# Spectral tower with token layers: unit 0's back product moved ahead of the second x product, and the top-2 picks made with match and replace

### What does this kernel compute?

```python
for i in range(4):                              # h: 16 x 32 x 64 x 64
    x1 = irfft2(mix(rfft2(h), fw[i]))           # 12 x 24 modes kept
    x1 = relu(conv1x1(x1, w1_w[i], w1_b[i]))
    h = h + conv1x1(x1, w2_w[i], w2_b[i])
h = conv1x1(relu(conv1x1(h, q1_w, q1_b)), q2_w, q2_b)
h = h + retention(layernorm(h))
# first mixture: weights are the softmax itself at the two best
probs = softmax(xf @ gate_w + gate_b); v, i = top_k(probs, 2)
cw = zeros((N, 8)).at[rows, i].add(v)
h = h + sum_e(cw[:, e] * (gelu(xf @ W1[e] + b1[e]) @ W2[e] + b2[e]))
h = h + relu_attention(layernorm(h))
# second mixture: the two are divided by their sum
rw, re = top_k(softmax(tokens @ router_w.T), 2); rw = rw / max(rw.sum(), 1e-12)
out = tokens + sum_e(combine[:, e] * expert_e(tokens))
```

### What does the change do?

In layers 0 to 2 each of the three engines' lists takes unit 0 ahead of x product 1: TensorE the back product, ScalarE its high split, VectorE its low split. The order of everything else stays. In both mixtures `pick` no longer compares with the second largest and counts ties by three shifted sums: the two largest logits are copied into an eight-wide key filled up with -3.4e38, four `match_replace` operations overwrite the first match of each key in a row of 16 logits (eight of them filler), and an element is picked where the row was changed. The softmax steps after the tanh stay, each now with a wait of its own.

```diff
@@ the buffers
+    t.logits, t.left = (sb(n, [128, TILES, 2 * E]) for n in ("logits", "logits_left"))
+    t.two = sb("two_largest", [128, TILES, E])
+    t.gate = t.logits[:, :, 0:E]
@@ TensorE; ScalarE has the same with r_high_part and t_high_part, VectorE with r_low_part and t_low_part
                     if l < L - 1:
-                        t_product(l, 1)
                         for p in range(OG // 2):
                             for n in (2 * p, 2 * p + 1):
                                 u_product(l, n)
+                                if n == 0:
+                                    t_product(l, 1)
                             if p + 2 < OG // 2:
                                 t_product(l, p + 2)
@@ VectorE, last layer
-                            for x in t.ties:
-                                last = V.memset(x[:], 0.0)
-                            last.then_inc(ts["memset"], 1)
+                            V.memset(t.logits[:], LOWEST)
+                            V.memset(t.two[:], LOWEST).then_inc(ts["memset"], 1)
@@ VectorE, pick
-                    V.tensor_tensor(tie, t.gate, second, ALU.is_equal)
-                    gate_step(V.tensor_tensor(t.picked, t.gate, second, ALU.is_gt))
-                    V.tensor_reduce(t.row_max, t.picked, X_AXIS, ALU.add)
-                    gate_step(V.tensor_tensor(sum_a, tie, shifted(t.ties[0], 1), ALU.add))
+                    gate_step(V.tensor_copy(t.two[:, :, 0:2], t.top[:, :, 0:2]))
+                    for k in range(TILES):
+                        last = V.match_replace(t.left[:, k], t.two[:, k], t.logits[:, k], LOWEST)
+                    gate_step(last)
                     dve.wait_ge(ts["tanh"], n + 1)
-                    V.tensor_scalar(t.rest, t.prob, -1.0, 1.0, ALU.mult, ALU.add)
-                    gate_step(V.tensor_tensor(sum_b, sum_a, shifted(t.ties[1], 2), ALU.add))
-                    V.reciprocal(t.rest, t.rest)
-                    gate_step(V.tensor_tensor(sum_a, sum_b, shifted(t.ties[2], 4), ALU.add))
-                    V.scalar_tensor_tensor(t.prob, t.prob, 1.0, t.rest, ALU.add, ALU.mult)
-                    gate_step(V.tensor_tensor(sum_a, sum_a, wide(t.row_max), ALU.add))
-                    V.tensor_tensor(t.prob, t.prob, t.prob, ALU.mult)
-                    gate_step(V.scalar_tensor_tensor(tie, sum_a, 2.0, tie, ALU.is_le, ALU.mult))
-                    V.tensor_tensor(t.prob, t.prob, t.prob, ALU.mult)
-                    gate_step(V.tensor_tensor(t.picked, t.picked, tie, ALU.add))
+                    gate_step(V.tensor_scalar(t.rest, t.prob, -1.0, 1.0, ALU.mult, ALU.add))
+                    V.tensor_tensor(t.picked, t.gate, t.left[:, :, 0:E], ALU.not_equal)
+                    gate_step(V.reciprocal(t.rest, t.rest))
+                    gate_step(V.scalar_tensor_tensor(t.prob, t.prob, 1.0, t.rest, ALU.add, ALU.mult))
+                    gate_step(V.tensor_tensor(t.prob, t.prob, t.prob, ALU.mult))
+                    gate_step(V.tensor_tensor(t.prob, t.prob, t.prob, ALU.mult))
```

More of the change, by code:

```diff
@@ L39 @@
 POWER = 4
-PAD, HID = 4, 4
+HID = 4
+LOWEST = -3.4e38
 RING, Y_RING = 3, 4
@@ L260, in allocate @@
     t.var_eps, t.rstd, t.row_max, t.row_sum, t.inv_var = (view(TILES) for _ in range(5))
-    t.gate, t.prob, t.rest, t.top, t.picked, t.wgt = (view(TILES * E).rearrange("p (t e) -> p t e", e=E) for _ in range(6))
+    t.prob, t.rest, t.top, t.picked, t.wgt = (view(TILES * E).rearrange("p (t e) -> p t e", e=E) for _ in range(5))
     area, used = t.p[:].rearrange("p a b c -> p (a b c)"), [0]
@@ L264, in allocate @@
     t.g_full = [t.p[:].rearrange("p a b c -> p (a b c)")[:, n * BQ * 96:(n + 1) * BQ * 96].rearrange("p (n o) -> p n o", o=O4) for n in range(GP)]
-    t.ties = [sb(f"ties{i}", [128, TILES, PAD + E]) for i in range(3)]
+    t.logits, t.left = (sb(n, [128, TILES, 2 * E]) for n in ("logits", "logits_left"))
+    t.two = sb("two_largest", [128, TILES, E])
+    t.gate = t.logits[:, :, 0:E]
     t.minus_half, t.warm = sb("minus_half", [128, ST]), sb("warm", [128, 1])
@@ L1157, in _ @@
                     if l < L - 1:
-                        t_high_part(l, 1)
                         for p in range(OG // 2):
@@ L1161, in _ @@
                                 r_high_part(n)
+                                if n == 0:
+                                    t_high_part(l, 1)
                             if p + 2 < OG // 2:
@@ L1312, in _ @@
                     if l < L - 1:
-                        t_low_part(l, 1)
                         for p in range(OG // 2):
@@ L1316, in _ @@
                                 r_low_part(n)
+                                if n == 0:
+                                    t_low_part(l, 1)
                             if p + 2 < OG // 2:
@@ L1439, in pick @@
                 def pick(n):
-                    second = t.top[:, :, 1:2].broadcast_to((128, TILES, E))
-                    tie, sum_a, sum_b = (x[:, :, PAD:] for x in t.ties)
-                    shifted = lambda x, back: x[:, :, PAD - back:PAD - back + E]
-                    V.tensor_tensor(tie, t.gate, second, ALU.is_equal)
-                    gate_step(V.tensor_tensor(t.picked, t.gate, second, ALU.is_gt))
-                    V.tensor_reduce(t.row_max, t.picked, X_AXIS, ALU.add)
-                    gate_step(V.tensor_tensor(sum_a, tie, shifted(t.ties[0], 1), ALU.add))
-                    dve.wait_ge(ts["tanh"], n + 1)
-                    V.tensor_scalar(t.rest, t.prob, -1.0, 1.0, ALU.mult, ALU.add)
-                    gate_step(V.tensor_tensor(sum_b, sum_a, shifted(t.ties[1], 2), ALU.add))
-                    V.reciprocal(t.rest, t.rest)
-                    gate_step(V.tensor_tensor(sum_a, sum_b, shifted(t.ties[2], 4), ALU.add))
-                    V.scalar_tensor_tensor(t.prob, t.prob, 1.0, t.rest, ALU.add, ALU.mult)
-                    gate_step(V.tensor_tensor(sum_a, sum_a, wide(t.row_max), ALU.add))
-                    V.tensor_tensor(t.prob, t.prob, t.prob, ALU.mult)
-                    gate_step(V.scalar_tensor_tensor(tie, sum_a, 2.0, tie, ALU.is_le, ALU.mult))
-                    V.tensor_tensor(t.prob, t.prob, t.prob, ALU.mult)
-                    gate_step(V.tensor_tensor(t.picked, t.picked, tie, ALU.add))
+                    gate_step(V.tensor_copy(t.two[:, :, 0:2], t.top[:, :, 0:2]))
+                    for k in range(TILES):
+                        last = V.match_replace(t.left[:, k], t.two[:, k], t.logits[:, k], LOWEST)
+                    gate_step(last)
+                    dve.wait_ge(ts["tanh"], n + 1)
+                    gate_step(V.tensor_scalar(t.rest, t.prob, -1.0, 1.0, ALU.mult, ALU.add))
[4 more added lines that the diff above has]
+                    gate_step(V.tensor_tensor(t.prob, t.prob, t.prob, ALU.mult))
                 def weights(n):
```

### Where does the old version spend its time?

One profiled execution on the slowest core, in us unless ns is written; L12 is line 12 of the kernel. 1 busy time (PEld: TensorE's weight loads), 2 busy tenths in 40 slices (PEclk: granted clock), 3 DMA queues, 4 the chain that ended last, 5 costly groups with the idle time before them and its releaser, 6 DMA issues.

```text
span 217.1 us, 8759 instructions; the slowest of 8 cores (215.2 to 217.1 us)
## 1 busy us (share of the span) xinstructions
PE 203.1 (94%) x3887; PEld 138.0 (64%) x3887; DVE 157.9 (73%) x374; ACT 122.8 (57%) x251; POOL 101.5 (47%) x110
## 2 busy tenths in 40 slices
PE   8999989999999999999999998999999998999890
PEld 4578745586875667788556676874535555756380
DVE  7067669766776997376699737758875877996795
ACT  2167469754756987385589727557754606703230
POOL 9800262640790246044243851999990430841321
PEclk9999999999999999999999999999999999999997
DMA  5952007730000665000047620000000000000001
GB/s 106 262 187 83 3 1 229 225 88 3 6 3 3 173 217 172 3 3 3 6 145 208 185 100 6 3 3 3 0 3 0 0 3 0 3 2 0 0 3 24
DMA packets 5289, 13.39 MB, mean 62 GB/s; under 512 B 1189, under 2 KB 1762, under 8 KB 5252
## 3 DMA queue, kind: packets, MB, share of 16 engines
q1 hardware_dynamic: 5166, 12.74, 19.7%
q10 hardware_dynamic: 86, 0.09, 0.3%
HBM read 12.70 MB, written 0.13 MB: 59 GB/s over the span
## 4 chain that ended last, share of the span: by engine, by line
PE 70%; DVE 14%; ACT 7%; issue 3%; POOL 2%; DMA 1%; DVEq 0%; POOLq 0%
PE banks_a L826 4%; ACT r_h L1147 4%; PE banks_d L826 4%; PE banks_b L826 4%; PE banks_c L826 3%; PE banks_a L865 3%; PE banks_b L884 3%; PE banks_c L751 2%; PE banks_b L751 2%; PE banks_b L865 2%; PE banks_c L865 2%; PE banks_d L751 2%; PE banks_a L751 2%; PE banks_d L636 2%; DVE r_l L1310 2%
## 5 line engine op out<-in xcount | busy, mean ns | idle before, releaser
L504 POOL CAST gs_h<-mode_products 128x384 f16<-128x384 f32 x15 | 7.6, 504 | 26.6 <-ACT mode_products L1153 26.6
L1123 ACT ACTIVATE s_block_diagonal<-s_spectrum 32x384 f32<-32x384 f32 x24 | 12.5, 522 | 9.4 <-DVE s_spectrum L1254 5.7
L484 POOL TENSOR_TENSOR q_full<-pack_rest,q_w_spread 128x1024 f32<-128x1024 f32 x3 | 5.8, 1928 | 24.3 <-ACT q_w_spread L1138 14.8
L506 POOL TENSOR_TENSOR gs_l<-mode_products,gs_h 128x384 f16<-128x384 f32 x15 | 15.0, 1003 | 1.2
L636 PE MATMUL banks_b<-zeros 128*128 128x512 f16 x59 | 15.0, 381 | 0.0
L584 POOL TENSOR_TENSOR s_block_diagonal<-s_block_diagonal,minus_half 128x2 f32<-128x2 f32 x8 | 5.6, 694 | 18.0 <-DVE s_block_diagonal L1385 18.0
L1185 ACT ACTIVATE s_block_diagonal<-banks_c 64x256 f16<-64x256 f32 x8 | 3.0, 378 | 19.0 <-PE banks_c L985 18.9
L1310 DVE SCALAR_TENSOR_TENSOR r_l<-banks_a,r_h 128x512 f16<-128x512 f32 x16 | 10.3, 684 | 2.7 <-ACT r_h L1147 2.6
L1310 DVE SCALAR_TENSOR_TENSOR r_l<-banks_d,r_h 128x512 f16<-128x512 f32 x16 | 10.3, 683 | 2.1 <-ACT r_h L1147 2.0
L1310 DVE SCALAR_TENSOR_TENSOR r_l<-banks_b,r_h 128x512 f16<-128x512 f32 x16 | 10.3, 684 | 1.5 <-ACT r_h L1147 1.3
L1310 DVE SCALAR_TENSOR_TENSOR r_l<-banks_c,r_h 128x512 f16<-128x512 f32 x16 | 10.3, 683 | 1.5 <-ACT r_h L1147 1.3
(11 more groups left out here) (428 smaller groups left out, 735.1 us busy)
## 6 DMA issues: line engine op xcount, KB each, us to landing
mode_weights<-in_w_modes SPq DMA_DIRECT2D x18, 384.0 KB, 3.8
mode_weights<-in_w_modes SPq DMA_DIRECT2D x3, 768.0 KB, 9.0
head_acc<-in_x_head SPq DMA_DIRECT2D x8, 64.0 KB, 2.3
mode_weights<-in_split_h SPq DMA_DIRECT2D x1, 512.0 KB
mode_weights<-in_split_x SPq DMA_DIRECT2D x1, 500.0 KB
pack_token<-in_token SPq DMA_DIRECT2D x1, 362.0 KB, 3.5
pack_half<-in_half SPq DMA_DIRECT2D x1, 312.0 KB, 2.8
pack_last<-in_last SPq DMA_DIRECT2D x1, 256.0 KB, 3.2
```

Source lines behind the costliest of these rows:

```text
L504: P.tensor_copy(y_spectrum(t, 0, n), t.g_full[n]).then_inc(gp_high, 1)
L506: P.tensor_tensor(y_spectrum(t, 1, n), t.g_full[n], y_spectrum(t, 0, n), ALU.subtract).then_inc(gp_low, 1)
L1123: A(placed(t, g, k), spread(t, g, k), cp).then_inc(bd_act, 1)
```

### How fast was the old version?

| | |
|---|---|
| median of 3 executions | 218.72 us |
| the profiled execution | 218.93 us |
| span of its slowest core (core 1) | 217.1 us |
| TensorE (PE) busy | 203.1 us, 94% |
| VectorE (DVE) busy | 157.9 us, 73% |
| ScalarE (ACT) busy | 122.8 us, 57% |
| GpSimd (POOL) busy | 101.5 us, 47% |
| granted TensorE clock, core 1 | 0.994 |
| chain that ended last | PE 70%, DVE 14%, ACT 7%, issue 3%, POOL 2% |
| layer 1, stretch 72.63 to 80.00 us (7.37 us) | PE busy 7.37, DVE 7.18, ACT 6.68 us |

### Did it help?

The edit cost 1.0% of the run time.

The changed kernel took 222.14 us (median of five, 220.99 to 226.69), beside 218.72 us before (218.52 to 220.15). The ratio is 1.0101, with a 95% interval of 1.0067 to 1.0135: slower by 2.2 us (1.5 to 3.0). The profiled execution was a disturbed one, in which core 4 alone needed 224.9 us; so every row of it is read from core 1, the core of the rows before, whose span went from 217.1 to 219.8 us.

The account below looks back on a forecast made before the run. The prediction took TensorE and VectorE together to bound the kernel where the units run. It added 2.2 us for three layers to 218.7 and took off 1.0 for the picks: 219.9 us, range 217.2 to 221.5.

Parts of the forecast that it names:

- Where TensorE would gain, and by how much: TensorE ahead of x product 1: unit 0 fills the 0.37 us idle, its high split starts some 1.2 us sooner.
- How late x product 2 would be: x product 2 starts about 1.1 us later, product 1's low split standing behind unit 0's splits on ScalarE and VectorE.
- What comes back: Some 0.35 us comes back at the forward product, which no longer waits for unit 0's low split.
- The loss by layer: Layers 0 to 2 with the new order: 0.75 us lost in each of three layers, 2.2 us.
- That nothing later absorbs it: After 72.63 us of layer 1 TensorE and VectorE have practically no idle time, so a delay there is kept.
- The picks: The new picks in both mixtures gain 1.0 us together.
- the second pick: From 2.37 to 2.05 us, 0.3 saved; four replacements take little more than the four MAX8, 0.37 us.
- the first: Product behind the first pick, 1.17 us beside GpSimd, 0.19 undisturbed, escapes if 0.3 us earlier; 0.7 gained.

### Why was the prediction right in direction and half the size?

The prediction was 219.9 us, 1.2 us over the time before; the kernel became 2.2 us slower (ratio 1.0101, 1.0067 to 1.0135). By that ratio it is 220.9 us from 218.72, inside the stated range of 217.2 to 221.5; the measured median itself, 222.14, lies over it.

In what follows the x products are TensorE's `t_product` calls 0 to 3, the units its `u_product` calls 0 to 7 and the forward products its `g_product` calls. Each x product and each unit is followed by a high split on ScalarE and then a low split on VectorE, and x product 2 has to wait for the low split of x product 1. Times "from the mark" count from the start of the high split of x product 0 in layer 1.

**The main cause.** With unit 0's back product ahead of x product 1, TensorE waits 1.03 us, once in each of layers 0 to 2, for the low split of x product 1 before it can start x product 2; before, this gap was 0.11 us in layers 1 and 2 and 0.16 in layer 0. With the new order alone the kernel was 3.4 us slower (ratio 1.0153, 1.0121 to 1.0185), and with forward product 0 taken into that wait it was only 1.0 us slower (1.0046, 1.0024 to 1.0067). So some two thirds of the loss by the new order is the uncovered wait. The new picks alone take 0.7 us off (0.85 by the traces: from the first mixture's maxima to the end of a core's span it is 34.5 us with the new picks and 35.3 to 35.4 with the old ones). Together that is 2.4 to 2.7 us, inside the 1.5 to 3.0 us of the whole change.

**Where TensorE would gain, and by how much: right.** It was said that unit 0 would fill the 0.37 us idle ahead of x product 1 and start its splits some 1.2 us sooner. Counted from the mark, unit 0 started 0.45 us before the point where x product 1 used to start, and its first high split started 4.25 - 3.03 = 1.22 us sooner (70.30 - 66.05 before, 69.82 - 66.79 after).

**How late x product 2 would be: right in kind, small in size, and named by its lesser half.** It was said that x product 2 would come 1.1 us later because the split of product 1 stands behind unit 0's splits. It came 1.37 us later (6.21 us from the mark, 4.84 before). The order of events was as forecast, and up to the end of unit 0's low split so were its times: 4.95 us from the mark (71.0 in the forecast), the same measured (70.45 + 1.29 - 66.79). Then product 1's low split was given 1.0 us, although such a split had taken 1.29 us in the rows before; it ended 6.15 us from the mark, not 5.95, and product 2 followed 0.06 later. What was not seen is how little of the 1.37 us is the queue. Only 0.42 us of it is: from the start of product 1 to that of product 2 it was 3.28 us, against 2.86. The other 0.95 us is that x product 1 itself starts later, as unit 0 takes TensorE for 1.40 us and fills only 0.45 us that were idle. With the splits put back into their old order, and only TensorE's list changed, the 2.86 us were restored, product 2 was still 0.95 us late, and the kernel was still 2.3 us slower (ratio 1.0106, 1.007 to 1.0142).

**What comes back: a little less.** Forward product 0 no longer waits for unit 0's low split; it takes 0.71 us for 0.96, so 0.25 us came back and not 0.35. With 1.37 for 1.1 this makes 1.1 us a layer in place of 0.75: 3.2 us measured in the three layers, where 2.2 were summed. The loss by layer is the term that was mis-sized, and nearly the whole error.

**That nothing later absorbs it: right.** Unit 2 starts 1.11 us late in layer 1, and the stretch from the mark to the layer's last splits is 1.10 us longer; with the splits put back the two are 0.77 and 0.76, with the forward product ahead 0.40 and 0.39.

**What was not counted at all: the pair.** The prediction says nothing of what it costs to part two neighbouring units. Units 0 and 1 took 1.98 us when they followed each other, and 1.40 and 1.47 us with x product 1 between them, 0.89 us more. In the changed kernel this hides in the wait, since unit 1 is done 1.03 us before x product 2 may start. Once the wait is filled it shows: of the 0.40 us a layer that remain, the pair is the one large positive term (0.89), beside a wait of 0.32, against which stand 0.45 of filled idle time, the 0.25 of the shorter forward product, and the 0.11 that was idle before x product 2. No run put the pair back by itself, so its share is read from the rows, not shown by an experiment. The Trainium skill, "TensorE: Matmul & The Clock Gate", Part 3 on packing small matmuls, says that matmuls with few contraction rows run at the same time when they lie in different row groups; the rows agree, since units 0 and 1 use different 64 of the 128 rows and their matmuls overlap in time when they are neighbours (unit 1's first starts at 69.31 us, unit 0's last at 69.89). The overlap is partial: all 24 took 1.98 us, not 1.40.

**The picks: a little smaller, and the larger part by luck.** A gain of 1.0 us was forecast: 0.3 in the second pick and 0.7 in the first. The picks alone, with the old order, saved 0.7 us (ratio 0.997, 0.9947 to 0.9994), and 0.85 by the traces. The second pick went from 2.37 to 2.28 us and saved 0.09: four match-and-replace steps, each with a load of its keys, took 0.71 us (208.71 to 209.42), not little more than the 0.37 us of the four maxima. The first saved 0.78 us between the two mixtures' maxima, for a reason that lies beside the pick: the product that follows it starts at 188.08 us and ends 0.19 later, while GpSimd's operation begins at 188.12. Before, it began 0.05 us behind GpSimd's and took 1.17 us. The forecast was that it would come 0.3 us earlier and so escape; against GpSimd it came only 0.09 us earlier and escaped by 0.04. That is luck, though it repeats: with the new picks the product took 0.19 us on all eight cores in both traces that have them, with the old picks 1.15 to 1.17 us on all eight cores in each of the four others. The Trainium skill, "SBUF — State Buffer", in its summary for kernel authors, states that a VectorE operation with two SBUF inputs and a GpSimd operation that reads SBUF block each other, the later one until the first is done. The trace agrees: the blocked product ended at 185.85 us, about when the first of GpSimd's two operations would be done (184.63 us, 2.31 us for both: an estimate of 185.8). After the change the product that norms the weights starts at 188.62 and takes 0.72 us, beside 0.19 in the second mixture; it ends at 189.34, about when the first of the two operations there would be done (188.12 + 1.16).

### What carries over to other kernels?

When a step is moved ahead of another to fill an idle gap, compare its whole length with the gap: what is over (here 1.40 us against 0.45) delays the other step and all that its split releases, and the work that used to cover the split is now in front of it. Ask for each wait what still stands between the producer and the waiter in the engine's list, and if a wait must stay, put independent work into it, as forward product 0 ahead of x product 2 did for 0.7 us a layer. Before tearing apart neighbours that use different rows of the array, count what it costs: 1.98 us together were 2.87 us apart here, though a wait hid it until the wait was filled.

### What did the runs show of the hardware that was not expected?

What stands next to a group of matmuls changes what it costs. Twelve matmuls of 32 rows and 512 columns took 1.40 us alone and another twelve 1.47 us, but all 24 in succession, in two different halves of the rows, 1.98 us; in the pair, matmuls of unit 1 start at 69.31 us, before the last of unit 0 (69.89), though unit 0 stands first in the program.

One match-and-replace over 128x16 elements took 0.16 us and its load of eight keys 0.09, and one pair followed the other every 0.15 us (208.79, 208.93, 209.08, 209.22). A maximum of eight over 128x8 costs about 0.1 us (0.37 for four).

A start 0.09 us earlier beside GpSimd made an operation 0.98 us shorter (1.17 to 0.19), of which 0.78 us was left at the second mixture. So a measured gain of one small step can be mostly that of its timing against GpSimd, and may not last when the work ahead of it changes.
